# A graph network kernel whose preparation is reordered

### What does this kernel compute?

```python
h = relu(layernorm(x))
for k in range(3):                       # first layer
    msg = concat(h[dst], h[src], e, cond) @ U_W[k].T + U_b[k]
    h = gru(segment_sum(msg, dst), h)    # Wih, Whh, bih, bhh of round k
x = x + h
h = relu(layernorm(x))                   # second layer
w = norm * exp(-(relu(lam) + 1e-4) * dt)
x = x + segment_sum(h[src] * w, dst)
```

### What does the change do?

- Rows of edges are loaded as 128 rows of 896 neighbours (3.5 KB each) instead of 7 times 128 rows of 128; the first 96 partitions are loaded without waiting for the padding, the rest after it. The stores of `dst_dram` and `rec_dram` have the same long rows. The load of x moves from ScalarE's queue to SyncE's, behind the store of `dst_dram`; `src` is loaded there as well.
- The positions, and the starts worked out from them, are taken in three parts (`starts(0)` to `starts(2)`), with the layer norm's statistics between them.
- Of the nine blocks of records three are turned before the first batch (`WFIRST = 3`), the other six between the batches of half 0.
- `row_tables` becomes a generator: a piece of it runs after batch 1 and after each batch from 7 on. Its rows move to partition 96 of `sumE`, so that ScalarE need not wait for the tables before it writes `stageW`. The wait for the tables moves to the end of half 0.
- `batch_hot` waits for the last window of the batch whose buffer it takes (`hot_used`), not for the whole group of 6 windows that holds it.
- ScalarE's copy into `hp[1]` moves from group 2 of half 0 to group 12.

```diff
+TABLES_FROM = 7
+
+TP = 96
+
+PADDED = 96
+
+WFIRST = 3
...
-        T = [area[0:1, t0w + n * TROW:t0w + (n + 1) * TROW] for n in range(4)]
-        assert t0w + 4 * TROW <= atW + HBLK * HI * BD
+        T = [sumE[TP:TP + 1, n * TROW:n * TROW + NW + 1] for n in range(3)]
+        assert 3 * TROW <= ND + SW
         spanF = T[0][:, 0:2 * NBLK]
...
+        TURN_REC = (0, 2, 4)
+
+        def rec_bank(q):
+            return TURN_REC[q] if q < WFIRST else 6
...
+        def load_rows(eng, rows, dram, signal):
+            row = CT * P
+            eng.dma_start(rows.rearrange("p t e -> p (t e)")[0:PADDED, :],
+                          dram[0:PADDED * row].rearrange("(p e) -> p e", e=row)).then_inc(signal, 16)
+
+        def load_last(eng, rows, dram, total, signal):
+            row = CT * P
+            full = total // row
+            flat = rows.rearrange("p t e -> p (t e)")
+            eng.dma_start(flat[PADDED:full, :],
+                          dram[PADDED * row:full * row].rearrange("(p e) -> p e", e=row)).then_inc(signal, 16)
+            eng.dma_start(flat[full:full + 1, 0:total - full * row],
+                          dram[full * row:total].rearrange("(p e) -> p e", p=1)).then_inc(signal, 16)
 
         @block.sync
         def _(sp):
+            load_rows(sp, rowDst, dst, dst_in)
+            load_rows(sp, rowSrc, src, src_in)
             sp.wait_ge(pad_ready, 1)
-            load_rows(sp, rowDst, dst, E, dst_in)
-            load_rows(sp, rowNext, dst[1:E], E - 1, dst_in)
+            load_last(sp, rowDst, dst, E, dst_in)
+            load_last(sp, rowSrc, src, E, src_in)
+            sp.wait_ge(dst_in, 3 * 16)
+            sp.dma_start(dst_dram.rearrange("(p t) e -> p (t e)", p=P),
+                         rowDst.rearrange("p t e -> p (t e)")).then_inc(dst_stored, 16)
+            load_rows(sp, rowNext, dst[1:E], next_in)
+            load_last(sp, rowNext, dst[1:E], E - 1, next_in)
+            sp.wait_ge(pad_ready, 2)
...
+            sp.wait_ge(xpad_ready, 1)
+            sp.dma_start(x_nat[:, 0:HI - 1, :],
+                         x[0:(HI - 1) * P, :].rearrange("(t p) f -> p t f", p=P)).then_inc(x_in, 16)
+            sp.dma_start(x_nat[0:N - (HI - 1) * P, HI - 1, :], x[(HI - 1) * P:N, :]).then_inc(x_in, 16)
             sp.wait_ge(recs_ready, 1)
-            sp.dma_start(rec_dram.rearrange("(t p e) f -> p t (e f)", p=P, e=P),
-                         rowRec.rearrange("p t e f -> p t (e f)")).then_inc(rec_stored, 16)
+            sp.dma_start(rec_dram.rearrange("(p t e) f -> p (t e f)", p=P, e=P),
+                         rowRec.rearrange("p t e f -> p (t e f)")).then_inc(rec_stored, 16)
 
...
-                gather(gathered, gath[:, q, :], dst_dram[:, :], rowIdx[:, q:q + 1], P)
+                gather(gathered[q // (WQ // 3)], gath[:, q, :], dst_dram[:, :], rowIdx[:, q:q + 1], P)
             pool.wait_ge(rec_stored, 16)
-            pool.wait_ge(start_ready, 1)
             for q in range(WQ):
+                pool.wait_ge(start_ready, q // (WQ // 3) + 1)
                 gather(recs_got[q], recsG[:, q, :, :].rearrange("p e f -> p (e f)"), rec_dram[:, :], startI[:, q:q + 1], P)
...
             act.sem_inc(rz_ready, AHEAD)
+            load_rows(act, rowDt, dt_in, rows_in)
+            load_rows(act, rowNorm, norm_in, rows_in)
             act.dma_start(lamB[:, :], lam.rearrange("(o c) -> o c", o=1).broadcast_to([P, 1])).then_inc(small_in, 16)
             act.dma_start(condB[:, :], cond.rearrange("(o c) -> o c", o=1).broadcast_to([P, 2])).then_inc(small_in, 16)
-            act.wait_ge(pad_ready, 2)
-            load_rows(act, rowDt, dt_in, E, rows_in)
-            load_rows(act, rowNorm, norm_in, E, rows_in)
-            load_rows(act, rowSrc, src, E, rows_in)
-            act.wait_ge(xpad_ready, 1)
-            act.dma_start(x_nat[:, 0:HI - 1, :],
-                          x[0:(HI - 1) * P, :].rearrange("(t p) f -> p t f", p=P)).then_inc(x_in, 16)
-            act.dma_start(x_nat[0:N - (HI - 1) * P, HI - 1, :], x[(HI - 1) * P:N, :]).then_inc(x_in, 16)
+            act.wait_ge(pad_ready, 1)
+            load_last(act, rowDt, dt_in, E, rows_in)
+            load_last(act, rowNorm, norm_in, E, rows_in)
             act.wait_ge(lam_ready, 2)
-            act.wait_ge(rows_in, 9 * 16)
+            act.wait_ge(rows_in, 6 * 16)
...
-                if h == 0 and b0 == TBLK and d == 0:
-                    act.wait_ge(tables_ready, 1)
...
+                    for q in range(WFIRST, WQ):
+                        if h == 0 and n == (q - WFIRST + 1) * EB // PAIR:
+                            tab_out_of(q)
                     pair_out(h, n)
-                    if h == 0 and n == 2:
+                    if h == 0 and n == 12:
                         act.wait_ge(rest_ready, 1)
                         nc.scalar.copy(hp[1][:, :, :], h0).then_inc(h2_ready, 1)
...
+            nc.vector.memset(rowDst[PADDED:P], NODST)
+            nc.vector.memset(rowSrc[PADDED:P], 0)
+            nc.vector.memset(rowNext[PADDED:P], NODST)
+            nc.vector.memset(rowDt[PADDED:P], 0.0)
+            nc.vector.memset(rowNorm[PADDED:P], 0.0).then_inc(pad_ready, 1)
             nc.vector.memset(rowG, NODST).then_inc(pad_ready, 1)
-            nc.vector.memset(rowSrc[:, CT - 1, :], 0)
-            nc.vector.memset(rowDt[:, CT - 1, :], 0.0)
-            nc.vector.memset(rowNorm[:, CT - 1, :], 0.0).then_inc(pad_ready, 1)
...
+            dve.wait_ge(src_in, 3 * 16)
+            nc.vector.tensor_single_scalar(rowLoI, rowSrc, P - 1, ALU.bitwise_and).then_inc(int_ready, 1)
+            nc.vector.tensor_single_scalar(rowHi, rowSrc, 7, ALU.arith_shift_right).then_inc(int_ready, 1)
...
+            vio = rowDt
+            dve.wait_ge(next_in, 3 * 16)
+            link(nc.vector.tensor_tensor(vio, rowDst, rowNext, ALU.is_gt))
+            nc.vector.tensor_reduce(viol[:, :], vio.rearrange("p t e -> p (t e)"), AX.X, ALU.max).then_inc(viol_ready, 1)
+
+            def starts(n):
+                sl = slice(n * WQ // 3, (n + 1) * WQ // 3)
+                dve.wait_ge(gathered[n], WQ // 3 * 16)
+                link(nc.vector.tensor_tensor(below[:, sl, :], gath[:, sl, :],
+                                             lows[:, sl].rearrange("p (q o) -> p q o", o=1)
+                                             .broadcast_to([P, WQ // 3, P]), ALU.is_lt))
+                link(nc.vector.tensor_reduce(posF[:, sl], below[:, sl, :], AX.X, ALU.add))
+                link(nc.vector.scalar_tensor_tensor(startF[:, sl], ciF[:, sl], float(P), posF[:, sl], ALU.mult, ALU.add))
+                link(nc.vector.tensor_scalar(startF[:, sl], startF[:, sl], okB[:, 0:1], None, ALU.mult))
+                nc.vector.tensor_copy(startI[:, sl], startF[:, sl]).then_inc(start_ready, 1)
+
+            dve.wait_ge(const_ready, 4)
+            dve.wait_ge(viol_summed, 1)
+            nc.vector.tensor_scalar(v781[:, :], bank[1][:, 0:1], 0.5, float(NCH - 1), ALU.is_gt, ALU.mult)
+            link(nc.vector.tensor_scalar(okB[:, :], bank[1][:, 0:1], 0.5, None, ALU.is_lt))
+            def tile_stats(t0, t1):
+                for t in range(t0, t1):
+                    last = nc.vector.bn_stats(stats[:, t, :], x_nat[:, t, :])
+                return last
+
+            def norm_stats():
+                for t in range(HI):
+                    last = nc.vector.bn_aggr(mv[:, t, :], stats[:, t, :])
+                link(last)
+                nc.vector.tensor_scalar(mv[:, :, 1], mv[:, :, 1], EPS, None, ALU.add).then_inc(var_ready, 1)
+
+            def norm_scale(n):
+                dve.wait_ge(std_ready, n)
+                link(nc.vector.reciprocal(rstd[:, :], rstd[:, :]))
+                nc.vector.scalar_tensor_tensor(mscale[:, :], mv[:, :, 0], -1.0, rstd[:, :], ALU.mult,
+                                               ALU.mult).then_inc(scale_ready, 1)
+
+            starts(0)
+            dve.wait_ge(x_in, 32)
+            link(tile_stats(0, HI))
+            norm_stats()
+            starts(1)
+            norm_scale(1)
+            starts(2)
+
...
+            def wait_released(b):
+
+                if (b + 1) * EB % PAIR == 0:
+                    dve.wait_ge(win_done, (b + 1) * EB // PAIR)
+                else:
+                    dve.wait_ge(hot_used, sum((n + 1) * EB % PAIR != 0 for n in range(b + 1)))
 
             def batch_hot(b):
                 r = b % RING
...
                 if b * EB // P != groups - 1 or b * EB % P < EB:
                     dve.wait_ge(tab_out, groups)
                     dve.wait_ge(key_out, groups)
-                wait(dve, win_done, pairs_of((b - RING + 1) * EB))
+                if b >= RING:
+                    wait_released(b - RING)
...
             dve.wait_ge(const_ready, 5)
             pending = []
+            key_relative(0)
+            dve.wait_ge(grp_turned, 1)
+            link(nc.vector.tensor_copy(dstG[:, :, 0], bank[4][:, 0:NG]))
+            for j in range(GJ - 1, -1, -1):
```

(125 more changed lines are left out.)

76 lines of the change are left out of this document (21 added, 55 removed).

### What does the profiler show before the change?

How to read it: one execution, slowest core, us unless ns; L and a number is a source line. 1 busy time by engine, 2 the same in 40 slices (tenths; PEclk the granted TensorE clock), 3 DMA queues, 4 the chain that set the end, 5 groups by cost and what they waited for, 6 DMA issues and landing times.

```text
span 1103.9 us, 17732 instructions
## 1 busy us (share of the span) xinstructions
PE 916.3 (83%) x7339; PEld 591.3 (54%) x7340; DVE 518.6 (47%) x1161; ACT 306.0 (28%) x589; POOL 42.5 (4%) x46
## 2 busy tenths in 40 slices
PE   0360898988876898898898799999699999599997
PEld 0250767777773777777344355554345554344454
DVE  4779969789673987968035401122401112500001
ACT  1561525253440535344223211112211111400000
POOL 2542000000000000000000000000000000000000
PEclk9995999899987989998899899999899999699999
DMA  5440276665826557582960053432052405446862
GB/s 162 144 126 19 66 288 155 226 206 175 266 68 262 145 205 231 161 270 66 382 260 1 1 209 112 195 132 105 1 209 105 163 1 232 186 171 260 340 274 59
DMA packets 134329, 183.22 MB, mean 166 GB/s; under 512 B 108526, under 2 KB 119247, under 8 KB 122594
## 3 DMA queue, kind: packets, MB, share of 16 engines
q1 hardware_dynamic: 129672, 175.67, 45.2%
q0 software_dynamic: 1008, 3.54, 1.0%
q10 hardware_dynamic: 3562, 2.80, 0.9%
HBM read 117.16 MB, written 64.83 MB: 165 GB/s over the span
## 4 chain that ended last, share of the span: by engine, by line
PE 61%; DVE 27%; issue 4%; ACT 4%; ACTq 2%; DVEq 1%; SPq 1%; DMA 0%
PE psum L1227 19%; PE psum L1310 12%; PE psum L1205 9%; DVE area L836 8%; DVE area L833 4%; DVE area L831 3%; PE psum L1250 3%; PE psum L1251 3%; PE psum L1146 2%; DVE area L844 2%; DVE sumE L857 2%; PE psum L1133 2%; PE psum L1240 2%; PE psum L1241 2%; PE psum L1254 1%
## 5 line engine op out<-in xcount | busy, mean ns | idle before, releaser
L1133 PE MATMUL psum<-area 128*128 128x150 bf16 x1050 | 166.3, 240 | 77.1 <-DVE area L836 64.0
L1227 PE MATMUL psum<-area,hp 128*128 128x450 f16 x1050 | 208.6, 360 | 5.3 <-DVE hp L1043 5.3
L1227 PEld LDWEIGHTS psum<-area,hp 128*128 128x128 bf16 x1050 | 103.7, 99 | 110.6 <-issue 12.3
L1135 PE MATMUL psum<-area 128*128 128x75 bf16 x1050 | 161.1, 203 | 0.1
L1134 PE MATMUL psum<-area 128*128 128x75 bf16 x1050 | 161.0, 203 | 0.0
L1133 PEld LDWEIGHTS psum<-area 128*128 128x128 bf16 x1050 | 107.0, 102 | 89.9 <-DVE area L836 32.9
L836 DVE TENSOR_TENSOR area<-area 128x760 bf16<-128x760 bf16 x315 | 154.7, 545 | 0.0
L624 ACT ACTIVATE area<-psum 128x450 f16<-128x450 f32 x175 | 96.7, 552 | 160.6 <-PE psum L1135 160.3
L1310 PE MATMUL psum<-area,firstAgg 128*128 128x450 f32 x350 | 135.8, 549 | 6.2 <-ACT firstAgg L583 6.2
L1007 DVE SCALAR_TENSOR_TENSOR area<-psum,bgate,area 128x450 f32<-128x450 f32 x21 | 14.4, 685 | 207.2 <-ACT area L657 207.2
L1146 PE MATMUL psum<-area,x_all 128*65 128x32 f32 x1568 | 107.9, 230 | 0.0
(11 more groups left out here) (192 smaller groups left out, 768.8 us busy)
## 6 DMA issues: line engine op xcount, KB each, us to landing
w_dram<-area SPq DMA_DIRECT2D x35, 1125.0 KB, 16.1
area<-c_dram SPq DMA_DIRECT2D x14, 2812.5 KB, 9.5
area<-w_dram SPq DMA_DIRECT2D x7, 5625.0 KB, 16.2
x_all<-in_edge_attr SPq DMA_DIRECT2D x196, 128.0 KB, 2.9
c_dram<-area SPq DMA_DIRECT2D x7, 2812.5 KB, 9.3
rec_dram<-area SPq DMA_DIRECT2D x1, 2240.0 KB, 9.1
out<-x_all SPq DMA_DIRECT2D x6, 256.0 KB
area<-in_dst SPq DMA_DIRECT2D x2, 384.0 KB
```

Of the source, the lines that this page charges most:

```text
L1133: nc.tensor.matmul(ps, lo, K[:, 0:2, :], start=True, stop=False)
L1135: last = nc.tensor.matmul(ps[:, 1, :], lo, K[:, 3, :], start=False, stop=True)
L1227: last = nc.tensor.matmul(psP[J % 2][:, 0:HALF], hp[q][:, s, :], strmC[n % 3][:, s, :], start=s == 0 and q == 0, stop=s == HI - 1 and q == 2)
```

### How fast was the old version?

| | us |
|---|---|
| median of 3 runs | 1104.5 (1103.51 to 1104.83) |
| the profiled execution's own time | 1106.12 |
| its span | 1103.9 |
| PE busy | 916.3 (83%) |
| DVE (VectorE) busy | 518.6 (47%) |
| ACT (ScalarE) busy | 306.0 (28%) |
| POOL (GpSimd) busy | 42.5 (4%) |
| mean granted clock of TensorE | 0.937 of full |

### What happened to the run time?

The edit hardly moved the run time (+0.37%).

| | before | after |
|---|---|---|
| median | 1105.05 us (1102.72 to 1109.12, 14 runs) | 1109.69 us (1105.31 to 1114.31, 14 runs) |
| ratio of the times, 95% interval | | 1.0037 (1.0022 to 1.0052): slower |
| span of the profiled execution | 1103.9 us | 1108.1 us (its own time 1110.31 us) |
| mean granted clock of TensorE | 0.937 | 0.932 |
| first batch of one-hots begins | 69.25 us | 53.19 us |

What follows compares the result with a forecast made beforehand. The prediction took VectorE to bound half 0 and to carry most of the new preparation. From 1104.5 us it took 15 us for the earlier first product and 3.5 us for later halves: 1086 us, range 1075 to 1096.

Steps and rivals of the forecast that it cites:

- The gather of records: Preparation: with x loaded later and the starts worked out in thirds, the records' gathers start near 38 us instead of 49.11.
- The first batch of one-hots: End of preparation: it follows the records' gathers by about 10 us instead of 20, starting near 49 us, 20 us gained.
- The moved work on records: Half 0: VectorE takes over work on records 3 to 8, about 5 us that lay before the first batch.
- Half 0 would be bound by VectorE's work: Half 0: VectorE, busy 12.21 of 13 us, bounds it; the first product comes 15 us earlier, not 20.
- the sum: Whole kernel: 1104.5 us less 15 us for the earlier first product and 3.5 us in later halves gives 1086 us.
- The 28 us of tables: Half 0: splitting VectorE's 28 us of tables does not shorten them; they are only spread over the half.
- The finer release of the ring's buffers: Later halves: one-hot batches wait less for their buffers, perhaps 0.6 us in each of six halves, 3.5 us together.
- a way to the other side: Half 0: table pieces, ScalarE copies and turned records starve the windows; product 5 us later, 1109 us; slower had chance 0.04.

### Why was the prediction wrong?

I forecast 1086 us (1075 to 1096) from 1104.5; measured were 1109.69 against 1105.05, ratio 1.0037 (1.0022 to 1.0052). The main cause is a loop of waits that the change creates in half 0, the first 15 batches of windows: TensorE turns a deferred block of records only after VectorE has copied the keys of the block before, and VectorE does that behind a one-hot batch that itself waits for TensorE's windows. Copying the keys one batch earlier, and nothing else, brought the time to 1101.89 us, 7.8 us less than the changed kernel and 0.9974 of the kernel before (0.9958 to 0.9990), and moved the first product from 153.93 to 144.03 us.

Point by point:

- The gather of records would start near 38 us: right, 37.51 us.
- The first batch of one-hots would follow 10 us later, 20 us earlier than before: the 10 us were too short. It took 15.7 us, and the first batch came 16.1 us earlier. VectorE did the first block's key only at 45.51 us: the load of x ended at about 31 us, and the statistics, the other starts and the groups' reductions stood ahead of it. With all nine blocks turned first, the rest of the new preparation brought the first batch only 3.2 us forward: 12.9 of the 16.1 us are work deferred into the half.
- The moved work on records would cost VectorE 5 us in half 0: right. Its six instructions on keys before the turning (L828) and eight copies behind it (L834) take 5.1 us there.
- Half 0 would be bound by VectorE's work, so that the moved work was all that had to be added: here the prediction failed. I read VectorE's 12.21 us of 13 in the kernel before as a property of the half. It held only while the ring of three buffers kept the engines apart. Between the first batch and the first product VectorE idled 20.0 us of 100.7 instead of 3.9 of 79.6. These 16 us are the term that the sum lacks; 11.5 of them went when the keys were copied one batch earlier, and with them 11.2 of the 12.9 us that VectorE had waited for TensorE's windows. I had looked at how much work moved and not at what each moved piece waits for.
- The 28 us of tables of the spare path would only be spread over the half, at no other cost: wrong in size, twice. First, they were not 28 us of work: two of their instructions were held up by GpSimd (6.31 and 6.62 us, where they take 0.25 and 0.70 us in the changed kernel), 12 us in all. In the changed kernel the same wait fell on two one-hots, 10 us. Second, spreading has a cost that I put at nothing, though it did not show here. In the changed kernel putting them back into one piece made no difference (1110.84 us), since VectorE had idle time anyway. With the keys copied earlier and ScalarE's copy into `hp[1]` put back to its early place, one piece took 1095.53 us and the pieces 1100.10. In one piece the tables fill a wait for TensorE's first windows, and the additions of edge attributes don't pause behind them (listed waits of VectorE 1.3 us instead of 7.0).
- The finer release of the ring's buffers would give 3.5 us over the later halves: not seen in the changed kernel. From first product to end it has 954.2 us (1108.1 - 153.93) against 955.1. The first product ran at a mean granted clock of 0.92 and took 15.55 us against 14.45, and the half behind it took 62.0 us against 59.7. In the kernel with the earlier keys and the early `hp[1]` copy that half took 59.4 us, and the six periods from the first to the seventh product 369.6 us against 373.8 before (in the changed kernel 373.1). That is 4.2 us less, but from the first product to the end it has 953.3 us (1097.2 - 143.90), only 1.8 less than before. The release was not run by itself, and what it gives stays open.
- I had named a way to the other side: pieces of tables, ScalarE's copies and turned records starve the windows, the product starts 5 us later, and the time is 1109 us. The product came 5.1 us later. That the numbers fit is in part luck: 5 us were not worked out from any wait, 1109 us holds only if the finer release gives nothing, and of the three causes the pieces of tables made no difference here (1110.84 us in one piece). The turned records were the cause, by the place of the key copy; ScalarE's copies were not tested. I had given this side a chance of 0.04. The path was in the diff: two waits in `turn_records` and the place of `key_out_of`.

In sum, for the profiled executions: 4 us less from the preparation (16.1 instead of 20), 16 us of idle time and nearly 3 us less from the later halves (0.9 instead of 3.5) make 23 of the 23.7 us between forecast and measurement.

What the low granted clock of TensorE costs inside the loop stays open. Between the first batch and the first product it was 0.69 instead of 0.81. With matmuls added ahead of batches 3 to 14 the changed kernel took 1120.11 us and the clock still was 0.50 to 0.67 from 90 to 130 us.

The Trainium skill, in "Perfetto Trace Analysis", section "Optimization Strategy", says that interleaving stages bound by different engines may improve a kernel. The tables and the one-hots are both VectorE's, and interleaving them hid nothing: it cost 4.6 us where the loop was shortened (1100.10 against 1095.53 us).

### What carries over to other kernels?

Before work is moved between the turns of a ring, write down for every moved piece what it waits for and who waits for it, and follow the loop once around. Here TensorE's batch `b` came to need VectorE's `b + 2`, which needed TensorE's `b - 1`, so a ring of three left no slack and the engines took turns. That an engine was 94% busy in a stage (12.21 of 13 us) says what bounds it only for the order of waits it had. A long instruction on a busy engine need not be work: look whether another engine holds it up. Work of the bounding engine was not hidden by spreading it over that engine's own stage; a place where it already waited was better.

### What did the runs show of the hardware?

Two subtractions of 3200 columns on GpSimd each held one VectorE instruction up until they ended. In the changed kernel the first runs from 67.58 us for 6.57 us, and the one-hot at L865, 0.73 us elsewhere, takes 6.79 us in the chain. The Trainium skill, in "SBUF — State Buffer", section "Who interferes with whom", states that a VectorE instruction with two inputs in SBUF contends with a GpSimd instruction that reads SBUF; the trace agrees, as L865 has two. The size of the held instruction did not matter: in the kernel before, the same subtractions held up two instructions of the tables that work on one partition.

```profile
77.63 6.31 DVE L864 CAST grpFirst<-area 1x196 int32<-1x196 f32 x1
87.40 6.62 DVE L876 TENSOR_SCALAR area<-area 1x1050 int32<-1x1050 int32 x1
```

So the cost was no new one for VectorE. Moving the second subtraction to an earlier place changed the time by no more than the intervals resolve (1101.89 and 1100.10 us).

In the kernel with the earlier keys and the early copy TensorE was busy 15.66 of the 24 us from 116 to 140 us, and its granted clock was 0.57 on average. With eight small matmuls ahead of each batch from 3 on it was busy 22.61 us, and the clock was 1.00. The time moved from 1100.10 to 1099.29 us. In this stage, where VectorE was busy 20.98 of 24 us, the low clock of TensorE cost little, by an estimate from the 0.8 us gained and VectorE's added waits for windows (3.4 us instead of 1.4) some 3 us at most.

A busy TensorE did not have the full clock in every stretch: with 45 such matmuls ahead of one block it was busy all of 19.44 us (72.11 to 91.55 us), and the granted clock was 0.50.
